# Edge layers of a graph network: rows scaled per relation and turned, basis products mixed per edge on VectorE

### What is the reference?

```python
# one edge layer after another; x is 20000 x 256, there are 5000 edges
h = relu(layernorm(x))                       # layer one: relations, block-diagonal weights
agg = segment_sum(h[src] * edge_weight[:, None], edge_type * N + dst, R * N)    # R = 8
x = x + einsum('rnbi,rbio->nbo', agg.reshape(R, N, 8, 32), weight)
...
# layers two and three: W_r = sum over four bases of comps[r, b] * bases[b]
W = einsum('rb,bio->rio', comps, bases)
agg = segment_sum(h[src], edge_type * N + dst, R * N) * inv_cnt
y = einsum('rni,rio->no', agg.reshape(R, N, D), W) + h @ root + bias
```

### Which lines change?

Layer one becomes `layer_relations`: DVE multiplies each gathered row tile by the edge's eight coefficients (eight scaled copies of 256 columns), and TensorE transposes the copies, four of 128 columns to a PSUM bank, in place of products with diagonals. Layers two and three become `layer_bases`: TensorE turns the gathered rows once, multiplies each tile of edges by all four bases side by side (1024 columns), and DVE mixes the four products by the edge's four coefficients; the mixed rows are turned for the scan. The ring in PSUM holds two buffers of 1024 columns there instead of four of 512.

```diff
@@ -1397,7 +1397,7 @@
                 turn_rows_back(pe, m, sT[u], psR, back)
 
 
-def layer(nc, sem, m, k):
+def layer_relations(nc, sem, m, k):
 
 
 
@@ -1406,7 +1406,10 @@
     cut, cuts = Carve(m.work), Carve(m.xs)
     rows, hT = [cut(GD) for _ in range(NR)], [cut(4 * GD) for _ in range(2)]
     aT = [cut(GD) for _ in range(2)]
-    dg, wb = [cuts(G * J * P) for _ in range(2)], cuts(2 * R * P)
+    if k == 1:
+        dg, wb = [cuts(R * D) for _ in range(G)], cuts(2 * R * P)
+    else:
+        dg, wb = [cuts(G * J * P) for _ in range(2)], cuts(2 * R * P)
     h, oT = [b[:, :] for b in m.h], [b[:, :] for b in m.hT]
     if k < 3:
         rt = [cut(GD) for _ in range(2)]
@@ -1495,7 +1498,10 @@
 
             def gather(g):
                 u = g % NR
-                after(pool, turned, 16 * UNITS // 2 * (g - NR + 1) if k == 1 else 8 * (g - NR + 1))
+                if k == 1:
+                    after(pool, diags, G * (g - NR + 1))
+                else:
+                    after(pool, turned, 8 * (g - NR + 1))
                 for t in range(G):
                     pool.indirect_dma_start(
                         rows[u][:, t * D:(t + 1) * D], None, table,
@@ -1530,7 +1536,17 @@
             link = Link(dve, dve_own)
 
             def diagonals(g):
-                after(dve, turned, 8 * UNITS * (g - 1))
+                if k == 1:
+                    dve.wait_ge(rows_in[g % NR], 64 * (g // NR + 1))
+                    for t in range(G):
+                        at = (g * G + t) * R
+                        after(dve, turned, 16 * g - 8 + 2 * (t + 1))
+                        dve.tensor_tensor(
+                            dg[t].rearrange("p (r c) -> p r c", r=R),
+                            rows[g % NR][:, t * D:(t + 1) * D].unsqueeze(1).to_broadcast([P, R, D]),
+                            bc(coef[:, at:at + R], D), ALU.mult).then_inc(diags, 1)
+                    return
+                after(dve, turned, 8 * (g - 1))
                 for t in range(G):
                     at = (g * G + t) * J
                     last = dve.tensor_tensor(
@@ -1645,11 +1661,21 @@
                 if not 0 <= y < 2 * EG:
                     return
                 g = y // 2
+                if k == 1:
+                    c = y % 2
+                    for n, t, z in banks(y):
+                        pe.wait_ge(diags, G * g + t + 1)
+                        after(pe, tout, n - RING + 1)
+                        for r in range(4):
+                            at = (4 * z + r) * D + c * P
+                            last = pe.transpose(ring[n % RING][:, r * P:(r + 1) * P],
+                                                dg[t][:, at:at + P], m.ident[:, :])
+                        last.then_inc(turned, 1)
+                    return
                 pe.wait_ge(rows_in[g % NR], 64 * (g // NR + 1))
                 pe.wait_ge(diags, g + 1)
-                for n, t, z in banks(y):
-                    c = y % 2 if k == 1 else z
-                    o = t * J * P + (z * 512 if k == 1 else 0)
+                for n, t, c in banks(y):
+                    o = t * J * P
                     after(pe, tout, n - RING + 1)
                     pe.matmul(ring[n % RING], rows[g % NR][:, t * D + c * P:t * D + (c + 1) * P],
                               dg[g % 2][:, o:o + 512], start=True, stop=True).then_inc(turned, 1)
@@ -1721,6 +1747,294 @@
                 if k == 2 and live(g - 1):
                     back_rows(g - 1)
...
+def layer_bases(nc, sem, m, k):
...
+    rows, msg = [cut(GD) for _ in range(NR)], [cut(GD) for _ in range(2)]
+    rT, aT = [cut(GD) for _ in range(2)], [cut(GD) for _ in range(2)]
+    wb = m.xs[:, 0:2 * NB * D]
...
+    ring = [m.PS[:, i * 1024:(i + 1) * 1024] for i in range(2)]
+    ps0, ps1 = m.PS[:, 2048:3072], m.PS[:, 3072:4096]
...
+    use_no, uses = {}, []
+    for one in [("rows", 0)] + [one for g in range(EG) for one in
+                                [("rows", g + 1)][0:EG - 1 - g] + [(g, t) for t in range(G)]]:
+        use_no[one] = len(uses)
+        uses.append(one)
+
+    def slot(*one):
+        return ring[use_no[one] % 2]
...
+            def mix(g, t):
+                out = msg[g % 2][:, t * D:(t + 1) * D]
+                ps = slot(g, t)
+                c = coef[:, (g * G + t) * NB:(g * G + t + 1) * NB]
+                dve.wait_ge(prods, g * G + t + 1)
+                if t == 0:
+                    after(dve, mturned, g - 1)
+                link(dve.tensor_scalar(out, ps[:, 0:D], c[:, 0:1], None, ALU.mult))
+                for b in range(1, NB):
+                    last = dve.scalar_tensor_tensor(out, ps[:, b * D:(b + 1) * D], c[:, b:b + 1], out,
+                                                    ALU.mult, ALU.add)
+                    if b < NB - 1:
+                        link(last)
+                last.then_inc(mixed, 1)
...
+            def own(g):
+                u = g % 2
+                dve.wait_ge(oprods, g + 1)
+                if k == 2:
+                    dve.wait_ge(biased, g + 1)
+                    dve.tensor_tensor(x_of(g), x_of(g), ps1, ALU.add).then_inc(oout, 1)
+                    return
+                after(dve, sent[u], g // 2 * 16 * G)
+                link(dve.tensor_tensor(tiles(res[u]), tiles(ps1),
+                                       m.b12_b.unsqueeze(1).to_broadcast([P, G, D]), ALU.add))
+                dve.tensor_tensor(res[u], res[u], x_of(g), ALU.add).then_inc(oout, 1)
+
+            OWN = 2 if k == 2 else 3
+            for g in range(EG + 3):
+                if live(g - OWN):
+                    own(g - OWN)
+                if live(g - 1):
+                    scan(g - 1)
+                if live(g):
+                    mix(g, 0)
+                    mix(g, 1)
+                if k == 3 and live(g - 1):
+                    rest(g - 1)
+                if live(g):
+                    mix(g, 2)
+                    mix(g, 3)
...
+            def turned_out(g):
+                act.wait_ge(turned, g + 1)
+                after(act, prods, G * (g - 1))
+                act.activation(rT[g % 2], slot("rows", g), ACT.Copy).then_inc(tout, 1)
...
+            def space(*one):
+                if use_no[one] > 1:
+                    g, t = uses[use_no[one] - 2]
+                    if g == "rows":
+                        pe.wait_ge(tout, t + 1)
+                    else:
+                        pe.wait_ge(mixed, g * G + t + 1)
+                return slot(*one)
+
+            def turn_rows(g):
+                pe.wait_ge(rows_in[g % NR], 64 * (g // NR + 1))
+                turn(pe, m, each(rows[g % NR]), space("rows", g), turned)
+
+            def product(g, t):
+                ps = space(g, t)
+                pe.wait_ge(tout, g + 1)
+                for c in range(2):
+                    for z in range(2):
+                        last = pe.matmul(ps[:, z * 512:(z + 1) * 512],
+                                         rT[g % 2][:, c * 512 + t * P:c * 512 + (t + 1) * P],
+                                         wb[:, c * NB * D + z * 512:c * NB * D + (z + 1) * 512],
+                                         start=(c == 0), stop=(c == 1))
+                last.then_inc(prods, 1)
...
+            def msg_turn(g):
+                pe.wait_ge(mixed, (g + 1) * G)
+                after(pe, scanned, g)
+                if k == 3:
+                    after(pe, otout, g - 1)
+                turn(pe, m, each(msg[g % 2]), ps0, mturned)
...
+            OWN = 2 if k == 2 else 3
+            turn_rows(0)
+            pe.wait_ge(w_in, 32)
+            for g in range(EG + 3):
+                if live(g + 1):
+                    turn_rows(g + 1)
+                if live(g - OWN):
+                    own(g - OWN)
+                if live(g - 1):
+                    msg_turn(g - 1)
+                if live(g):
+                    product(g, 0)
+                    product(g, 1)
+                if live(g - 1):
+                    back_rows(g - 1)
+                if live(g):
+                    product(g, 2)
+                    product(g, 3)
+                if k == 3 and live(g - 2):
+                    own_turn(g - 2)
...
@@ -1938,7 +2252,7 @@
                 one(nc, own, m)
         for k in (1, 2, 3):
             with step(nc) as own:
-                layer(nc, own, m, k)
+                (layer_relations if k == 1 else layer_bases)(nc, own, m, k)
```

More of the change, by code:

```diff
@@ L1723, in _, with live, x_of, group_of @@
                 spread(2 * g + 2)
+def layer_bases(nc, sem, m, k):
+    NR = 3
+    cut = Carve(m.work)
+    rows, msg = [cut(GD) for _ in range(NR)], [cut(GD) for _ in range(2)]
+    rT, aT = [cut(GD) for _ in range(2)], [cut(GD) for _ in range(2)]
+    wb = m.xs[:, 0:2 * NB * D]
+    h, oT = [b[:, :] for b in m.h], [b[:, :] for b in m.hT]
+    rt = res = [cut(GD) for _ in range(2)]
+    ring = [m.PS[:, i * 1024:(i + 1) * 1024] for i in range(2)]
+    ps0, ps1 = m.PS[:, 2048:3072], m.PS[:, 3072:4096]
```

(189 more changed lines are left out.)

### What did one profiled run look like?

The page is one execution under the profiler, slowest core; times in us unless marked ns, Lnnn a source line. Parts: engine busy times, 40 slices in busy tenths (PEclk is TensorE's granted clock), DMA queues, the critical chain, the costliest instruction groups (busy, mean ns, idle before and its releaser), DMA issues. The chain is left out here.

```text
span 2484.4 us, 24009 instructions
## 1 busy us (share of the span) xinstructions
PE 1846.0 (74%) x7189; PEld 1190.8 (48%) x7189; DVE 1269.9 (51%) x3626; ACT 852.0 (34%) x1491; POOL 813.0 (33%) x631
## 2 busy tenths in 40 slices
PE   3650059999999999952444699997899969998233
PEld 2450037777777777741222244443455535554223
DVE  4891757777777777634777243333223215453122
ACT  0110046766766676610111244443223213231000
POOL 0006124344344444306442311100432033322676
PEclk9995579999999999965555799999999989999676
DMA  4002024444444444313442211101221021111322
GB/s 109 0 0 61 12 111 172 172 176 168 172 180 164 173 184 161 154 33 100 117 121 87 102 42 51 51 35 54 85 65 61 33 68 61 54 42 48 116 84 78
DMA packets 94780, 233.27 MB, mean 94 GB/s; under 512 B 26180, under 2 KB 52149, under 8 KB 88758
## 3 DMA queue, kind: packets, MB, share of 16 engines
q1 hardware_dynamic: 72268, 175.44, 19.7%
q0 software_dynamic: 22400, 56.46, 7.8%
HBM read 92.21 MB, written 142.02 MB: 94 GB/s over the span
## 5 line engine op out<-in xcount | busy, mean ns | idle before, releaser
L1671 PE MATMUL PS<-big,xs 128*128 128x512 f32 x960 | 417.1, 593 | 2.3 <-ACT big L1600 2.3
L1654 PE MATMUL PS<-xs,big 128*128 128x512 f32 x640 | 288.1, 602 | 59.1 <-DMA big<-hn_d,idx 43.3
L1600 ACT ACTIVATE big<-PS 128x512 f32<-128x512 f32 x320 | 190.0, 597 | 383.3 <-PE PS L1654 382.8
L1550 DVE TENSOR_TENSOR_SCAN big<-big,PS 128x512 f32<-128x512 f32 x60 | 73.2, 1261 | 434.0 <-PE PS L1671 434.0
L1671 PEld LDWEIGHTS PS<-big,xs 128*128 128x128 f32 x960 | 182.4, 190 | 225.4 <-issue 224.5
L948 POOL TENSOR_TENSOR xs<-xs,bias_b 128x1024 f32<-128x1024 f32 (+1 forms) x40 | 92.7, 2317 | 393.0 <-ACT xs L451 393.0
L1654 PEld LDWEIGHTS PS<-xs,big 128*128 128x128 f32 x640 | 121.6, 194 | 202.7 <-issue 142.2
L1500 POOL DMA_INDIRECT big<-hn_d,idx x80 | 90.6, 1132 | 281.8 <-PE PS L1654 260.5
L496 PE MATMUL PS<-hT,wr 128*128 128x512 f32 (+1 forms) x400 | 179.8, 593 | 3.1 <-ACT hT L1624 2.2
L1106 PE MATMUL PS<-w,hT 128*128 128x272 f32 x632 | 162.0, 400 | 10.5 <-ACT hT L1041 10.5
L487 PE MATMUL PS<-wr,h 128*128 128x256 f32 x628 | 145.0, 384 | 23.3 <-ACT h L1062 23.3
(11 more groups left out here) (277 smaller groups left out, 3113.9 us busy)
## 6 DMA issues: line engine op xcount, KB each, us to landing
xt_d<-xh SPq DMA_DIRECT2D x39, 1056.0 KB, 3.9
xs<-in_x SPq DMA_DIRECT2D x39, 512.0 KB, 4.3
hn_d<-xh SPq DMA_DIRECT2D x39, 512.0 KB
yn_d<-xh SPq DMA_DIRECT2D x39, 512.0 KB, 3.0
out<-xs SPq DMA_DIRECT2D x39, 512.0 KB, 2.9
hn_d<-big SPq DMA_DIRECT2D x10, 512.0 KB, 4.8
hn_d<-h SPq DMA_DIRECT2D x10, 512.0 KB, 4.8
rt_d<-big SPq DMA_DIRECT2D x10, 512.0 KB
```

Of the source, the lines that this page charges most:

```text
L1600: act.activation(filled(y)[:, 4 * z:4 * z + 4, t * P:(t + 1) * P], ring[n % RING].rearrange("p (j e) -> p j e", j=4), ACT.Copy)\
L1654: pe.matmul(ring[n % RING], rows[g % NR][:, t * D + c * P:t * D + (c + 1) * P], dg[g % 2][:, o:o + 512], start=True, stop=True).then_inc(t ...
L1671: last = pe.matmul(ps0[:, c * 512:(c + 1) * 512], w, filled(y)[:, j, :], start=(j == 0), stop=(j == 7))
```

### How fast was the old version?

| what | value |
|---|---|
| device time, median of 3 runs | 2487.47 us (2486.65 to 2487.88) |
| the profiled execution: time, span | 2486.11 us, 2484.4 us |
| TensorE matmul busy | 1846.0 us (74%) |
| DVE busy | 1269.9 us (51%) |
| ScalarE busy | 852.0 us (34%) |
| L1671, products with the weights, all three layers | 417.1 us busy, 960 records |
| L1654, products with the diagonals, all three layers | 288.1 us busy, 640 records |

### Did it help?

Run time went down by 4.9%.

| what | before | after |
|---|---|---|
| device time, median | 2487.3 us (2486.65 to 2487.88, 4 runs) | 2365.83 us (2364.03 to 2367.68, 4 runs) |
| ratio, with 95% interval | | 0.9512 (0.9495 to 0.9528) |
| the profiled execution's span | 2484.4 us | 2366.0 us |
| from the start to TensorE's first work in layer two | 1745.69 us | 1685.08 us |
| from there to its first work in layer three | 275.61 us | 235.31 us |

The kernel became 121.5 us faster. Of the 118.4 us between the two profiled executions, 60.6 came before layer two began, 40.3 from layer two and 17.5 from layer three; what stands behind layer three has no part in it (192.0 us from TensorE's last work in layer three to the end, 191.8 before).

What follows compares the result with a forecast made beforehand. The prediction took TensorE to bound all three edge layers, so work taken from it comes off the end. Gains of about 50, 52 and 43 us sum to 145 us off 2487.5, giving 2342 us, range 2318 to 2375.

Steps and rivals of the forecast that it cites:

- Layer one: First edge layer: 64 transposes (7.0 us) replace 32 diagonal records (14.1 us), 5.4 us off each step, about 50 us gained.
- the pacing: Layer one: ScalarE empties a bank in 0.597 us against about 0.43 for four transposes, so the four-bank ring paces part.
- DVE's scaled copies: Layer one: about 2.3 us a tile, fitting under the product with the weights; only the first group shows them.
- Layer two: Second edge layer: 7 us of diagonals replaced by two turns of 0.87 us, 5.1 us a step, about 52 us gained.
- the mixing: Layers two and three: sixteen DVE operations of about 0.45 us, 7.2 us a step; hidden in layer two.
- Layer three: Third edge layer: DVE about 17 us in a 21 us step, next turn waits some 0.7 us; about 43 us gained.
- the drain: End of layer three, while the pipeline empties: claimed to be a step longer, within that layer's gain of about 43 us.
- The strongest way to a slower end: Short transposes and new waits lower TensorE's clock; layer three's 21 us step doubles, about 2550 us; chance of slower 0.04.

### Why was the prediction right, and where its sizes were wrong?

The main cause of the outcome: before the change TensorE bounded all three layers (147.00 of 147 us busy in layer one, 235.87 of 240 in layer two, 261.63 of 280 in layer three), and the change gave it less to do. In layer one, 64 transposes a step at 0.109 us take the place of 32 records with diagonals at 0.43 us. With the new layer one alone the kernel took 2427.46 us, 60.6 us under 2488.05, half of the gain. With the scaled copies multiplied by the identity instead of transposed, the kernel took 2434.42 us and the step 33.20 us instead of 26.20: the gain of that layer is the single record of a transpose. In layers two and three two turns of 0.87 us take the place of 7 us of diagonals in each step.

The direction held, and the measured 2365.83 us lie inside the stated range of 2318 to 2375; 2342 us was too low by 24. That it was no more is partly luck. Layer one gave 10.6 us more than forecast, layers two and three 37.2 less, and with only the forecast 50 us from layer one the time would have been about 2376 us by this estimate, just outside the range. By term:

- Layer one was put at 50 us (5.4 a step, the rest held up by ScalarE emptying the banks). It gave 60.6 us, 6.45 a step. The step that failed is the pacing, which had been given about 1.7 us of each step. ScalarE's copies of 0.628 us are indeed slower than the four transposes of a bank (0.43), but the two sets of 32 transposes in a step held TensorE for 3.49 and 3.79 us, against 3.5 without any pause: 0.3 us. The likely reason, not tried by itself, is that a half step fills eight banks and finds four of them free. DVE's scaled copies, put at 2.3 us a tile, took 2.29; TensorE waited for them in the first group only.
- Layer two was put at 52 us, 5.1 a step with the mixing hidden. The step fell by 5.12 us, and with half of the mixing left out it stayed at 19.81, so that was right. The layer gave 40.3 us. What the sum left out: the first product now stands behind the turn of the second group, which waits 3.36 us for its gather. One DVE addition was held up beside three GpSimd additions in a row (6.05 us, and 1.47 with these spaced), which cost TensorE 3.22 us and 1.7 us more in the product behind (8.71 us instead of 7.03, at a granted clock of 0.70 in 4 us of it). And from TensorE's last basis product to its first work in layer three it took 32.4 us instead of 28.8.
- Layer three was put at 43 us, with DVE at 17 us a step, a wait of 0.7 us for its order, and a drain that is a step longer. This is the term that failed most: it gave 17.5 us. DVE's amount was right (17.1 us a step). The mixing is sixteen operations of 0.48 us, put at 0.45, and a step ended 1.6 us over TensorE's 20.7, not 0.7. With half of the mixing left out the step fell from 22.29 to 21.25 us and the kernel took 2350.16 us, which shows DVE's chain on the path. The larger miss was the drain. The forecast named it, but ten steps at 5.1 less 0.7 us are 44, so it was allowed about 1 us: from TensorE's last basis product to its last work in the layer the time went from 18.7 to 36.0 us, 17.3 more. Of these 8.2 went with ScalarE's order, a copy behind a normalization that it didn't need: with that copy moved ahead (and the bias additions of layer two spaced), the drain took 27.8 us and the kernel 2350.53.
- The strongest way to a slower end, a lower granted clock, did not come: the clock was 1.00 in middle steps of layer one and 0.99 in those of layers two and three. It did fall where TensorE waited: in the last 36 us of layer three, of which TensorE was busy for 20.70, the mean was 0.76 (0.82 in the last 19 us before the change).

What stays open: how the other 9.1 us of the longer drain divide into the deeper pipeline's waits and the lower clock was not tried.

### What carries over to other kernels?

Where TensorE is never idle, price a change in its records and columns: a transpose of float32 data cost half of what a product with the identity cost. Then add up the fill and the drain of each stage by themselves, since a longer pipeline that wins 3.5 us in each of ten steps can give half of it back at its end. Before moving work within one engine's order, follow every engine that waits for it: moving DVE's normalization behind two mixes freed one wait of 1.2 us and opened another of 9.07 us through ScalarE's own order.

### What did the runs show of the hardware?

A DVE addition of 1024 columns with both inputs in SBUF took 6.05 us while GpSimd ran three additions of 6.95 us together, and 1.23 us in the step behind them; with GpSimd's additions spaced, the same one took 1.47 us. In both cases it ended 1.1 us after GpSimd's last addition beside it (1798.99 against 1797.91 us, 1791.88 against 1790.78), which fits a hold until GpSimd was done. Before the change GpSimd ran the same three additions in a row, but no such DVE addition met them. The Trainium skill, page "GPSIMD Engine Reference", section "Specifications", says that GpSimd shares its SBUF interfaces with VectorE and contends with DVE instructions that have two SBUF inputs; the trace agrees, with 6.05 against 1.23 us.

TensorE's clock rose to its upper level on transposes alone. In the windows of the kernel after, the first transposes of layer one follow 29.91 us of idle TensorE:

```profile
1394.00:1396.00 2.00, 1.96 (x8) 1.55 (x8) 2.00 (x1) 0.60 (x2) 1.70 (x2) 0.50 0.18 53
1396.00:1398.30 2.30, 1.97 (x8) 1.57 (x8) 2.30 (x3) 1.29 (x3) 2.00 (x2) 0.51 0.22 66
1398.30:1400.50 2.20, 1.09 (x8) 0.86 (x8) 2.20 (x2) 1.58 (x3) 1.90 (x2) 1.00 0.22 61
```

The first two groups of eight took 1.96 and 1.97 us at a granted clock of 0.50 and 0.51 (the 1.2 GHz level), the third 1.09 us at 1.00 (2.4 GHz), and nothing but transposes had run since the idle time. The Trainium skill, page "TensorE: Matmul & The Clock Gate", section "Part 4: PE-mode transpose", says that the full clock does not engage for transposes; here the trace differs, and the measurement decides. The same section gives about 275 ns for a 128 by 128 transpose of bf16 data inside a kernel, and the trace agrees for the length of one of float32, 278 ns on the mean. But eight in a row start 0.87 us before the next work, 0.109 us each, since they overlap, and it is this pace that the step feels.
